# Each tile's own rows enter the sum through a matrix product with a diagonal, in place of two vector additions

## The diff under test

The two additions on VectorE (`add_own`) and the column `own_scale` go. At step 12 of a tile VectorE writes `own_hot`, the identity times the power of two of each own row, as bfloat16; at step 15 TensorE multiplies it with the high and the low half of the own rows into the tile's bank, in the middle of the chunks' accumulation. `dinv` then comes in with the rest of the bank, where the bank is added to V, still at step 4 of the next tile; that addition now itself waits for V to be loaded. The buffer of the own rows comes free with the second product instead of the second addition.

```diff
--- before.py
+++ after.py
@@ -104,6 +104,7 @@
         bias = sb("bias", [P, 2, D], F32)
         extra_row = sb("extra_row", [P, PAIR], F32)
         extra_hot = sb("extra_hot", [P, P], BF16)
+        own_hot = sb("own_hot", [P, P], BF16)
         extra_index = sb("extra_index", [P, 1], U32)
         extra_dst = sb("extra_dst", [P, 1], F32)
         src_cols = sb("src_cols", [P, COLS], U16)
@@ -117,7 +118,6 @@
         row_square = sb("row_square", [P, TILES], F32)
         row_scale = sb("row_scale", [P, TILES], F32)
         row_factor = sb("row_factor", [P, TILES], F32)
-        own_scale = sb("own_scale", [P, TILES], F32)
         dst_slots = sb("dst_slots", [P, 2 * PER_TILE], F32)
         dst_in_tile = sb("dst_in_tile", [P, 2 * PER_TILE], F32)
         zeros_r = sb("zeros_r", [P, P], F32R)
@@ -231,7 +231,7 @@
         s = {}
         for name in (
             "setup_done", "pads_set", "dst_loaded", "src_loaded", "bias_loaded", "g_x_turned",
-            "pair_hi", "pair_split", "factors_ready", "squared", "dst_placed", "own_added", "own_linked", "own_loaded", "combined_stored",
+            "pair_hi", "pair_split", "factors_ready", "squared", "dst_placed", "own_ready", "own_summed", "own_loaded", "combined_stored",
             "combine_loaded", "m_split", "v_kept", "q_biased", "rows_bias_loaded",
             "moment_split", "o_turned", "consts_set", "columns_ready", "undo_ready", "stairs_ready", "bias_summed", "degrees_flat", "degrees_turned", "chunk_indexed", "extra_indexed", "extra_staged",
             "chunk_summed", "extra_landed", "extra_summed", "raw_rounded",
@@ -414,7 +414,7 @@
 
             def own_load(seq):
 
-                sp.wait_ge(s["own_added"], freed(seq, 1))
+                sp.wait_ge(s["own_summed"], freed(seq, 1))
                 sp.dma_start(own_rows, dram_rows(table, seq, P)).then_inc(s["own_loaded"], 16)
 
             def combine_load(seq):
@@ -782,7 +782,7 @@
 
             link = linked("dve_chain", 0, 0)
 
-            for name in ("g_x_split", "bins_ready", "own_added", "gcn_combined", 
+            for name in ("g_x_split", "bins_ready", "own_ready", "gcn_combined", 
                          "v_kept", "q_biased", "q_stats", "q_scaled", "m_split", "o_split", "o_norm_ready",
                          "o_stats1", "o_stats2", "o_final", "chunk_hot"):
                 dve.sem_inc(s[name], LEAD)
@@ -834,7 +834,6 @@
                                        ALU.arith_shift_right, ALU.arith_shift_left))
                 link(dve.tensor_scalar(scale, scale, 2.0 ** 50, 2.0 ** -60, ALU.mult, ALU.max))
                 link(dve.reciprocal(factor, scale))
-                dve.tensor_tensor(own_scale[:, a:b], scale, dinv[:, a:b], ALU.mult)
                 dve.tensor_tensor(factor, factor, dinv[:, a:b], ALU.mult).then_inc(s["factors_ready"], 1)
 
             def pair_split(n):
@@ -1023,16 +1022,12 @@
                                   column(dst_in_tile, seq % 2 * PER_TILE + k), scale_of(row), ALU.is_equal, ALU.mult)\
                     .then_inc(s["chunk_hot"], 1)
 
-            def add_own(seq):
-
-                dve.wait_ge(s["combine_loaded"], seq * 16 + 16)
+            def own_scaled(seq):
+
                 dve.wait_ge(s["own_loaded"], seq * 16 + 16)
-                link = linked("own_linked", seq, 1)
-                hi, lo = halves(own_rows)
-                link(dve.scalar_tensor_tensor(combine[:, :], hi, column(own_scale, seq), combine[:, :],
-                                              ALU.mult, ALU.add))
-                dve.scalar_tensor_tensor(combine[:, :], lo, column(own_scale, seq), combine[:, :],
-                                         ALU.mult, ALU.add).then_inc(s["own_added"], 1)
+                dve.wait_ge(s["own_summed"], freed(seq, 1))
+                dve.tensor_scalar(own_hot[:, :], ident[:, :], scale_of(own_rows), None, ALU.mult)\
+                    .then_inc(s["own_ready"], 1)
 
             def extra_chunks(seq, surplus):
 
@@ -1047,7 +1042,7 @@
 
             def combine_tile(seq):
 
-                dve.wait_ge(s["own_added"], done(seq))
+                dve.wait_ge(s["combine_loaded"], seq * 16 + 16)
                 dve.wait_ge(s["gcn_summed"], done(seq))
                 dve.scalar_tensor_tensor(combine[:, :], gcn_banks[seq % 2][:, :], column(dinv, seq), combine[:, :],
                                          ALU.mult, ALU.add).then_inc(s["gcn_combined"], 1)
@@ -1195,8 +1190,8 @@
                         extra_chunks(seq, surplus)
                     if k == 4 and seq > 0:
                         combine_tile(seq - 1)
-                    if k == 16:
-                        add_own(seq)
+                    if k == 12:
+                        own_scaled(seq)
                 if q == STEPS:
                     combine_tile(FULL)
                 for t, at in in_flight(qv_at, QV_TILES, q):
@@ -1247,7 +1242,7 @@
 
         @block.tensor
         def _(pe):
-            for name in ("g_x_turned", "g_summed", "bins_used", "chunk_summed", "gcn_summed", 
+            for name in ("g_x_turned", "g_summed", "bins_used", "chunk_summed", "own_summed", "gcn_summed",
                          "v_summed", "q_summed", "m_summed", "o_turned", "o_normed", "o_products"):
                 pe.sem_inc(s[name], LEAD)
             pe.sem_inc(s["extra_summed"], LEAD)
@@ -1382,6 +1377,13 @@
                           skip_group_check=True)
                 pe.matmul(gcn_banks[seq % 2][:, :], one_hot[:, k % HOT, :], lo, start=False, stop=False,
                           skip_group_check=True).then_inc(s["chunk_summed"], 1)
+
+            def own_product(seq):
+                hi, lo = halves(own_rows)
+                pe.wait_ge(s["own_ready"], done(seq))
+                pe.matmul(gcn_banks[seq % 2][:, :], own_hot[:, :], hi, start=False, stop=False, skip_group_check=True)
+                pe.matmul(gcn_banks[seq % 2][:, :], own_hot[:, :], lo, start=False, stop=False,
+                          skip_group_check=True).then_inc(s["own_summed"], 1)
 
             def end_tile(seq, surplus):
                 with pe.If(surplus > 0):
@@ -1560,6 +1562,8 @@
                     if k == AHEAD:
                         surplus = surplus_of(pe, seq)
                     chunk(seq, k)
+                    if k == 15:
+                        own_product(seq)
                     if k == PER_TILE - 1:
                         end_tile(seq, surplus)
 
```

## The computation

```python
def _gcn(x, edge_index, Wg, bg):
    loop = jnp.arange(N)
    src = concatenate([edge_index[0], loop]); dst = concatenate([edge_index[1], loop])
    deg = segment_sum(ones_like(src), dst, N)
    dinv = rsqrt(maximum(deg, 1e-12))
    coef = (dinv[src] * dinv[dst])[:, None]
    return segment_sum((x @ Wg)[src] * coef, dst, N) + bg

Q = relu(x @ Wq + bq); V = x @ Wv + bv
# _former: layer norm and relu of Q, then an angle H per row from its sum, scaled by the extremes of all rows
out = cosQ @ (cosQ.T @ V) + sinQ @ (sinQ.T @ V)        # divided by a norm per row
out = relu(layer_norm(out/norm + _gcn(x, edge_index, Wg, bg) + V, gamma, beta))
return layernorm(x + out)
```

## Baseline

| | |
|---|---|
| median of 3 runs | 1611.25 us |
| the profiled execution's own time | 1610.82 us |
| its span | 1609.0 us |
| TensorE (PE) busy | 1516.5 us, 94% |
| VectorE (DVE) busy | 1092.4 us, 68% |
| ScalarE (ACT) busy | 624.0 us, 39% |
| GpSimd (POOL) busy | 924.5 us, 57% |
| mean granted clock of TensorE | 0.985 |
| chain that ended last | PE 76%, DVE 11%, DMA 5%, ACT 4% |

### Profiler output for the unedited kernel

The page is one execution under the profiler, slowest core; times in us unless marked ns, Lnnn a source line. Parts: engine busy times, 40 slices in busy tenths (PEclk is TensorE's granted clock), DMA queues, the critical chain, the costliest instruction groups (busy, mean ns, idle before and its releaser), DMA issues.

```text
span 1609.0 us, 24721 instructions
## 1 busy us (share of the span) xinstructions
PE 1516.5 (94%) x7715; PEld 1024.8 (64%) x7715; DVE 1092.4 (68%) x3259; ACT 624.0 (39%) x1419; POOL 924.5 (57%) x1026
## 2 busy tenths in 40 slices
PE   4788899999999998999998999998999999999995
PEld 3566678766666664666665666665777777777763
DVE  6899756746556555655646566556888887878885
ACT  5999876632212222322222332222333333333332
POOL 0000000047777676777776777777777777777772
PEclk9999999999999998999999999999999999999997
DMA  6444444489999998888888888889999999999894
GB/s 231 139 158 158 171 150 145 167 275 321 317 323 312 327 321 268 285 283 275 272 275 251 274 287 277 275 270 283 298 292 311 307 308 293 308 298 309 283 306 137
DMA packets 172756, 423.86 MB, mean 263 GB/s; under 512 B 24142, under 2 KB 25802, under 8 KB 172616
## 3 DMA queue, kind: packets, MB, share of 16 engines
q0 software_dynamic: 71120, 236.74, 46.7%
q1 hardware_dynamic: 79980, 146.16, 26.4%
q10 hardware_dynamic: 21516, 39.29, 6.4%
HBM read 351.42 MB, written 70.67 MB: 262 GB/s over the span
## 4 chain that ended last, share of the span: by engine, by line
PE 76%; DVE 11%; DMA 5%; ACT 4%; issue 2%; POOL 1%; SPq 0%; DVEq 0%; ACTq 0%
PE bank L1260 16%; PE bank L1261 16%; PE bank L1262 16%; PE bank L1381 12%; PE bank L1383 11%; DVE stage L928 3%; DVE stage L924 2%; PE bank L1306 2%; DMA gathered<-scaled_g,index_slots 2%; DVE operands L937 1%; PE bank L1502 1%; DMA scaled_g<-pairs 1%; ACT stage L611 1%; ACT operands L590 1%; DMA combine<-values 1%
## 5 line engine op out<-in xcount | busy, mean ns | idle before, releaser
L541 POOL DMA_INDIRECT gathered<-scaled_g,index_slots x882 | 885.1, 1004 | 317.0 <-issue 184.4
L1022 DVE TENSOR_SCALAR one_hot<-iota_bf,dst_in_tile,gathered 128x128 bf16<-128x128 bf16 x882 | 269.6, 327 | 296.6 <-DMA gathered<-scaled_g,index_slots 277.1
L1260 PE MATMUL bank<-weights,operands 128*128 128x512 f32 x784 | 396.6, 506 | 7.4 <-DVE stage L944 5.4
L1381 PE MATMUL bank<-gathered,one_hot 128*128 128x512 f16 x882 | 347.0, 393 | 19.2 <-DVE one_hot L1022 18.8
L1383 PE MATMUL bank<-gathered,one_hot 128*128 128x512 f16 x882 | 338.8, 384 | 0.0
L1261 PE MATMUL bank<-weights,operands 128*128 128x512 f32 x784 | 312.0, 398 | 0.0
L1262 PE MATMUL bank<-weights,operands 128*128 128x512 f32 x784 | 310.9, 397 | 0.0
L1381 PEld LDWEIGHTS bank<-gathered,one_hot 128*128 128x128 bf16 x882 | 85.3, 97 | 207.2 <-issue 136.1
L526 POOL COPY dst_slots<-dst_cols 128x18 f32 x49 | 12.0, 244 | 331.3 <-issue 329.7
L1260 PEld LDWEIGHTS bank<-weights,operands 128*128 128x128 f32 x784 | 149.5, 191 | 71.3 <-DVE stage L944 7.3
L1262 PEld LDWEIGHTS bank<-weights,operands 128*128 128x128 f32 x784 | 148.2, 189 | 36.6
(11 more groups left out here) (233 smaller groups left out, 2500.7 us busy)
## 6 DMA issues: line engine op xcount, KB each, us to landing
stage<-in_x SPq DMA_DIRECT2D x96, 256.0 KB, 3.9
turned_x<-operands SPq DMA_DIRECT2D x37, 512.0 KB, 3.0
operands<-turned_x SPq DMA_DIRECT2D x37, 512.0 KB, 6.4
gathered<-scaled_g,index_slots POOLq DMA_INDIRECT x882, 4.9
stage<-values SPq DMA_DIRECT2D x50, 256.0 KB, 5.3
scaled_g<-pairs SPq DMA_DIRECT2D x49, 260.0 KB, 2.1
pairs<-scaled_g SPq DMA_DIRECT2D x49, 260.0 KB, 4.4
values<-stage ACTq DMA_DIRECT2D x49, 256.0 KB, 4.1
```

What stands on the lines that cost most here:

```text
L541: pool.indirect_dma_start(out=plain(row_ring[k % RING]), out_offset=None, in_=table, in_offset=bass.IndirectOffsetOnAxis(ap=index_slots[:, ...
L1022: dve.tensor_scalar(one_hot[:, k % HOT, :], iota_bf[:, :], column(dst_in_tile, seq % 2 * PER_TILE + k), scale_of(row), ALU.is_equal, ALU.m ...
L1260: pe.matmul(out_ap, a_hi, b_hi, start=start and n == 0, stop=False, skip_group_check=True)
L1381: pe.matmul(gcn_banks[seq % 2][:, :], one_hot[:, k % HOT, :], hi, start=k == 0, stop=False, skip_group_check=True)
```

## A guess before measuring

TensorE was taken to bound the kernel from 350 us; 1611 + 22 (new products) - 3 (output stage) - 3 (tail) = 1627 us, stated as 1628 us, with 1616 to 1636 us to hold 8 times in 10.

## On the chip

New time over old: 1.0097, so slower.

The kernel after takes 1626.70 us (median of 6 runs, 1626.08 to 1628.14) against 1611.05 us before (6 runs, 1610.54 to 1612.76): the ratio is 1.0097, 95% interval 1.0084 to 1.0110, which is 15.65 us (13.5 to 17.7). The profiled pair differs by 18.0 us in its spans; the profiled execution of the kernel after took 1628.84 us, 2.1 us above the median.

What follows compares the result with a forecast made beforehand.

Steps and rivals of the forecast that it cites:

- TensorE bounds the kernel from 350 us on: From 350 us: TensorE's products follow one another with no gap, a wide one every 0.23 us; VectorE is busy 68%.
- a pair costs its distance in the chain of waits: Each tile's new pair of wide products on TensorE: 0.45 us, so 22 us in 49 tiles, nearly all on the path.
- The end gives back up to 3 us: Last tile: V lands at 1589.75 us, the additions and last one-hot stand behind it; without the additions, up to 3 us less.
- 3 us come back in the output stage: 1100 to 1600 us: TensorE's weight loads wait 18.2 us for one-hots, mostly not late through the additions; 3 us given back.
- The sum: Whole kernel: 1611 + 22 - 3 - 3 = 1627 us, stated as 1628 us.
- The strongest other way: Output stage: VectorE paces it, all 18.2 us of one-hot waits vanish, the tail gives 3.3 us; 1612 us or little less.

## Afterwards

### Why the prediction was right

The main cause of the slowdown is the streaming time of 98 more 512-column products on TensorE, which has no gap to take them in. With these products doubled, the changed kernel took 1647.2 us instead of 1626.7, 20.5 us more; with an equal pair put into the kernel before and nothing else, it took 1631.6 us instead of 1611.0, 20.6 us more; with the new pair narrowed to 8 columns and everything else of the change kept, it took 1611.8 us, the time of before (1611.0).

- **TensorE bounds the kernel from 350 us on, and a pair costs its distance in the chain of waits, 0.45 us, not the 0.39 us duration of each.** Right. The trace after has the pair at 0.43 us, which is 21.1 us in 49 tiles against the 22 of the sum, and the two runs say 20.5 and 20.6. The Trainium skill, "TensorE: Matmul & The Clock Gate", section "Back-to-back issue gap", gives N / 2.4 + 2.5 ns at the full clock as the gap of a product taken by itself, an estimate of 216 ns for 512 columns; the trace agrees, with 0.22 us. The same section of the Trainium skill gives 131 ns as the sustained spacing of 512-column products in a stream with their weight loads; by it the 98 products would cost 12.8 us, an estimate. No run here shows it, and the two runs put each product at about 0.21 us: the measurement decides. The Trainium skill, "Perfetto Trace Analysis", section "Identifying the Most-Contended Engine", says that the busy share of matmuls is not a good measure of how close TensorE is to its roofline. The trace agrees that their recorded durations are no price: the new products are recorded as 379 ns long and stand 0.22 us apart.
- **The end gives back up to 3 us, since the last tile's V lands late and the additions, then the last one-hot (the 128x128 matrix that VectorE makes for each chunk), stand behind it.** Right. The changed kernel is 20.8 us behind at the last tile but one and 18.0 at the last: 2.8 us. With the additions kept and only a pair of products added, the loss stays at 19.9 us through both. Before, 3.3 us passed from V's landing at 1589.75 to the addition of the bank; after, TensorE was still at work for 0.9 us when V landed at 1610.0.
- **3 us come back in the output stage (from 1100 us on), where TensorE's weight loads wait 18.2 us for one-hots.** No run shows this term, and it was too large. At the last tile but one the changed kernel is 0.8 us behind the kernel that has an added pair and keeps the additions, so nothing is seen to come back there. In time the changed kernel is 4.9 us faster than that one, of which the last tile has 2.7 us in the traces; at most the 2.2 us left could have come back in the whole loop before it, and clocks and spread differ by as much. Leaving the additions out of the kernel before saved 3.0 us in all, and its trace gains nothing from the first tile (2.3 us ahead) to the last but one (1.6 us ahead). The late one-hots were not late because of the additions: those waits were still 16.5 us without any. That fits the reason given, that most of them stand behind other work or a late gather, but then even 3 us was too much.
- **The sum.** 22 - 3 - 3 = 16 us was forecast and 15.65 measured. By the timed runs the cost was 20.6 us and what came back 4.9 us, against 22 and 6: the cost was 1.4 us too high and the relief 1.1 us too high, and the two nearly cancel. By the traces it was 21.1 - 2.8 = 18.3 us, close to what the profiled pair shows (18.0) and 0.6 us above the interval of the timed difference (13.5 to 17.7). Part of the closeness is thus luck: an oversized gain in the output stage stood in for 2 to 3 us that the traces do not place. The profiled execution of the changed kernel was 2.1 us above its median and had some 7 us more at 1.2 GHz in the loop than the one before, which is of that size; whether it is the reason stays open.
- **The strongest other way, that VectorE paces the output stage and gives back all 18 us.** With the additions left out and nothing put in, the kernel before would then have fallen by 15 to 22 us. It fell by 3.0 us.

### What to carry to other kernels

Before work is moved to the engine that bounds the kernel, price it by the distance from one instruction to the next in the chain of waits, and add that in full; the time freed on another engine counts only where the bounding engine waits for it, and it has to be looked up whether that wait would end with the freed work. Here 73 us of additions on VectorE were worth 3.0 us when they alone went and 4.9 us in the whole change, and 98 products cost 20.5 us. What stands behind a late load was here worth most in the last tile, where nothing was left to hide it. And a difference of 2 or 3 us between two traces is not yet an effect: compare the granted clock stretch by stretch, and the profiled execution with the median, first.

### What was not expected of the hardware

The two 8-column products together move the next one by only 0.05 us in the trace, one eighth of a wide pair's 0.43 us, though each has its own 128x128 weight load of 0.10 us: the loads ran beside the stream. The granted clock shows 1.2 GHz, half of full speed, for 20 to 31 us of the main loop, and neither the 98 nor the 196 added products changed its mean over the span (0.985 in the profiles before, after and with the pair doubled). At the end of the kernel before TensorE had waited for the last one-hot, and its last pair of products then took 0.61 and 0.43 us in the chain, with 1.2 GHz granted, where the last pair after took 0.22 and 0.21 us at 2.4 GHz.
